# Moving VectorE's image statistics behind the softmax maximum in a fused attention and convolution kernel

### What is the reference?

```python
x = x + _L0_conv_ref(_gn(x), W_qkv, b_qkv, W_proj, b_proj)   # channel attention, 8 heads of 32 channels
x = x + _L1_conv_ref(_gn(x), codebook, bias)                 # depthwise 7x7 convolution

def _gn(v, G=32, eps=1e-05):          # group norm
    m, s = mean and variance of each of the 32 groups
    return (v - m) / sqrt(s + eps)

# _L0_conv_ref
p = einsum('oc,bchw->bohw', W_qkv, embedx) + b_qkv
att = softmax(einsum('bhdn,bhen->bhde', p, p) * hw ** -0.5)
out = einsum('oc,bchw->bohw', W_proj, einsum('bhde,bhen->bhdn', att, p)) + b_proj
```

### Which lines change?

GpSimd's folds wait for the negated maximum instead of the bias products. On VectorE the batch sums of image i+2 move from before the softmax to behind the maximum, the group sums to behind the attention weights (`att`), and `image_norm` to behind the first half of the Gram copy (`half_gram`) and the attention products with their sum.

```diff
             with pool.Fori(1, B // 2 - 1) as it:
                 for u in range(2):
                     i = it * 2 + u
-                    pool.wait_ge(bias_ready, i + 1)
+                    pool.wait_ge(nmax_ready, i + 1)
                     fold(i - 2, u)
                     power(i + 2)
                     parts(i + 2, u)
...
                 ins.then_inc(bias_ready, 1)
-                if further and not only(i, 0):
-                    dve.wait_ge(x_loaded[far], loads_until(cycle, turn, 2) * 16)
-                    sums = image_sums(far, QUARTERS)
                 dve.wait_ge(s_done, i + 1)
                 dve.wait_ge(bias_ready, i + 1)
                 soft.start(i)
...
                 if further and not only(i, 0):
-                    group_stats(i + 2, sums)
+                    dve.wait_ge(x_loaded[far], loads_until(cycle, turn, 2) * 16)
+                    sums = image_sums(far, QUARTERS[0:])
                 dve.wait_ge(exp_done, i * 2 + 2)
                 soft.link(V.reciprocal(srec, ssum))
...
                 if only(i, 0):
                     dve.wait_ge(x_loaded[2], 16)
                     group_stats(2, image_sums(2, QUARTERS))
-                if further:
-                    image_norm(i + 2, far)
+                if further and not only(i, 0):
+                    group_stats(i + 2, sums)
                 if more:
                     half_gram(i + 1, 0)
...
                 V.tensor_reduce(aw, w_att, AX.X, ALU.add).then_inc(aw_ready, 1)
+                if further:
+                    image_norm(i + 2, far)
                 if more:
                     half_gram(i + 1, 1)
```

### Where does the old version spend its time?

The page is one execution under the profiler, slowest core; times in us unless marked ns, Lnnn a source line. Parts: engine busy times, 40 slices in busy tenths (PEclk is TensorE's granted clock), DMA queues, the critical chain, the costliest instruction groups (busy, mean ns, idle before and its releaser), DMA issues.

```text
span 493.0 us, 10114 instructions
## 1 busy us (share of the span) xinstructions
PE 458.0 (93%) x3176; PEld 398.8 (81%) x3176; DVE 424.2 (86%) x1102; ACT 335.0 (68%) x824; POOL 171.1 (35%) x181
## 2 busy tenths in 40 slices
PE   1879999999999799999999989899999999999994
PEld 1667777877787587778777879899999999999994
DVE  4878888988898788889887675899999999999894
ACT  1356766676667468656876467778888888888850
POOL 3210144325432431444145158324333342516120
PEclk9999999999999899999999999999999999999999
DMA  7655385646664644565424010262717253434445
GB/s 242 190 92 90 102 180 114 127 125 150 118 139 99 161 85 120 136 139 117 122 50 86 17 23 13 46 164 72 207 52 209 77 157 112 122 117 117 119 142 135
DMA packets 115339, 57.74 MB, mean 117 GB/s; under 512 B 74546, under 2 KB 109054, under 8 KB 115294
## 3 DMA queue, kind: packets, MB, share of 16 engines
q1 hardware_dynamic: 115308, 57.37, 47.2%
HBM read 24.69 MB, written 17.05 MB: 85 GB/s over the span
## 4 chain that ended last, share of the span: by engine, by line
PE 45%; DVE 20%; ACT 14%; POOL 8%; issue 8%; DMA 2%; SPq 1%; POOLq 0%; DVEq 0%; ACTq 0%
PE bank L1078 12%; PE bank L1080 11%; PE bank L1079 10%; POOL band L453 6%; ACT band L534 5%; ACT yT L528 4%; PE bank L980 3%; DVE band L735 3%; DVE bn L691 3%; DVE bias L799 2%; PE bank L925 2%; PE bank L1022 2%; POOL columns_room L430 2%; PE bank L1030 2%; PE bank L936 1%
## 5 line engine op out<-in xcount | busy, mean ns | idle before, releaser
L552 ACT ACTIVATE band<-bank,edge 128x192 f32<-128x192 f32 x488 | 154.1, 531 | 31.6 <-PE bank L1080 26.2
L1078 PE MATMUL bank<-yT,band 128*128 (+1 forms) x512 | 104.1, 285 | 1.4 <-DVE nt_room L896 1.4
L504 POOL TENSOR_TENSOR yT<-yT,soft_room 128x2048 f32 (+3 forms) x20 | 66.7, 3343 | 105.5 <-DMA soft_room<-shift_rows 104.8
L1080 PE MATMUL bank<-yT,band 128*128 (+1 forms) x512 | 99.0, 275 | 0.0
L453 POOL TENSOR_TENSOR band<-band 128x1024 f32<-128x1024 f32 (+2 forms) x45 | 61.8, 1374 | 100.2 <-ACT band L575 51.3
L1079 PE MATMUL bank<-yT,band 128*128 (+1 forms) x512 | 95.6, 268 | 0.0
L980 PE MATMUL bank<-nt_room,yT 128*128 128x256 f32 x384 | 86.8, 379 | 0.0
L1078 PEld LDWEIGHTS bank<-yT,band 128*128 128x128 f32 x512 | 77.5, 191 | 3.2 <-issue 1.7
L980 PEld LDWEIGHTS bank<-nt_room,yT 128*128 128x128 f32 x384 | 72.0, 190 | 9.3
L1080 PEld LDWEIGHTS bank<-yT,band 128*128 128x128 f32 x512 | 77.7, 192 | 0.0
L1079 PEld LDWEIGHTS bank<-yT,band 128*128 128x128 f32 x512 | 77.7, 192 | 0.0
(11 more groups left out here) (113 smaller groups left out, 641.9 us busy)
## 6 DMA issues: line engine op xcount, KB each, us to landing
out<-yT SPq DMA_DIRECT2D x15, 1024.0 KB, 5.9
yT<-in_x SPq DMA_DIRECT2D x11, 1024.0 KB, 5.5
band<-in_x SPq DMA_DIRECT2D x4, 1024.0 KB, 5.4
weights<-table_rows SPq DMA_DIRECT2D x16, 256.0 KB, 3.4
soft_room<-shift_rows SPq DMA_DIRECT2D x16, 128.0 KB, 6.3
yT<-in_x SPq DMA_DIRECT2D x2, 512.0 KB, 4.2
out<-yT SPq DMA_DIRECT2D x2, 512.0 KB, 3.8
band<-band SPq DMA_TRANSPOSE x30, 4.6
```

Of the source, the lines that this page charges most:

```text
L504: return pool.tensor_tensor(own, own, shifts[:, u, chans, images].rearrange("p c b -> p b c").unsqueeze(3) .to_broadcast([P, images.stop - ...
L552: ins = nc.scalar.activation(dst, src, ACT.Copy, scale=keep)
L1078: T.matmul(dst[:, c, :, :], band[:, par, CB + ch, :], src, start=True, stop=False)
L1080: ins = T.matmul(dst[:, c, :, 0:HG - 1], band[:, par, ch, :], src[:, :, 1:HG], start=False, stop=True)
```

### How fast was the old version?

| | |
|---|---|
| time, median of 3 runs | 496.51 us (496.45 to 497.06) |
| profiled execution, its own time | 494.79 us |
| its span | 493.0 us |
| TensorE matmul busy | 458.0 us (93%) |
| VectorE busy | 424.2 us (86%) |
| ScalarE busy | 335.0 us (68%) |
| GpSimd busy | 171.1 us (35%) |
| chain that ended last | PE 45%, DVE 20%, ACT 14%, POOL 8%, issue 8% |

### What happened to the run time?

Slower: a run takes 4.8% more time than it did.

The changed kernel takes 519.0 us (518.58 to 522.82) against 496.48 us, a ratio of 1.0485 with a 95% interval of 1.0445 to 1.0525: slower by 22.5 us. The profiled executions have spans of 517.0 and 493.0 us.

What follows compares the result with a forecast made beforehand. VectorE's nearly full round per image, closed through ScalarE behind the mean, was taken as the bound; 10 x 1.2 + 3 x 0.4 = 13 us of delay gave 509 us, range 502 to 513.

Steps and rivals of the forecast that it cites:

- The round closes through the mean: Attention stage: ScalarE's pieces follow VectorE's mean of image i+2 without a gap, so a later mean delays the next round equally.
- The fold: GpSimd's folds in the attention stage: 4.3 us long, started about 2 us later, still ending before the power is due.
- The weights: Attention weights on VectorE: about 1.8 us sooner without the batch sums ahead of them, but the next round doesn't wait for those.
- The order: VectorE ahead of image_norm: 1.61 us of added operations fill a 0.55 us wait; mean 1.1 to 1.3 us later.
- the thirteen images with the new order of statistics: Attention-stage images counted in the sum: ten at 1.2 us and three at 0.4 us, 13 us together.
- The three rounds behind a turn of the loop: Rounds where ScalarE took up the image 0.76 us after the mean; earlier softmax removes that wait, leaving some 0.4 us each.
- The way to the other side: In six rounds stretched by a loop turn, TensorE's attention products come 1.8 us sooner: 490 us; chance of faster 0.09.

### Why was the prediction wrong?

The forecast was 509 us with a range of 502 to 513; 519.0 us was measured. The direction and the path were right; the sum put GpSimd's folds at nothing and left out image 0's round.

**The main cause.** The time of a round (VectorE's work from one image to the next) is set by when VectorE writes the mean of the image after next, and the change makes it 1.47 us later in an ordinary round, by two causes. One is the order on VectorE, 13.65 us: with GpSimd's folds cut to an eighth, which leaves nothing beside the scaling, the changed kernel took 507.53 us and the kernel before 493.88. The other is GpSimd's full fold, the remaining 9 us of the 22.5: it now runs while VectorE scales the attention weights, and the second scaling takes 1.07 us instead of 0.28.

**The round closes through the mean (right).** The prediction said that ScalarE's pieces follow the mean without a gap, so that a later mean delays the next round by as much. The mean went from 10.56 to 12.03 us into the round, and the round from 16.45 to 17.92: 1.47 us each.

**The fold (the step that failed).** The prediction put the folds at nothing, and checked them only against who waits for them: 4.3 us long, started 2 us later, over before the power is due. That was true; the power starts 1.22 us after the fold's end. It did not ask what VectorE does meanwhile. The weights, expected 1.8 us sooner, came 1.2 us sooner, the rest being the longer scaling, 0.79 us. With the short folds nine of the twelve rounds with a fold are 0.65 to 0.80 us shorter, and the three with late scores (below) 1.5 us, 11.25 us in all; the kernel before lost 1.9 us to its own folds, at the addition of the transposed scores, which leaves 9.4 us. Released by the bias products instead, the fold holds that addition (1.78 us for 0.42), and that kernel took 529.25 us. With the group sums and `image_norm` in their old places, and only the batch sums behind the maximum, it holds two steps of the group sums (0.48 and 0.53 us for 0.19), and the time was 502.69 us against 495.10. A sign was in the trace of before: in each ordinary round the addition took 0.61 us and ran beside the fold, and where image 14 began a fold together with its softmax, 1.68 us.

The Trainium skill ("SBUF — State Buffer", section "Who interferes with whom") says that a VectorE instruction in a two-port mode, or with two inputs in SBUF against a GpSimd instruction that reads SBUF, takes turns with GpSimd: the one that issues first holds the shared pair of ports for the whole instruction, and the other is blocked until its end. The trace agrees in when the held operations end: the second scaling was issued 0.04 us behind a fold part and ended 0.08 us after it, in each of the twelve rounds; the held addition, with two inputs in SBUF, ended 0.28 us after its part. No row shows the mode of the scaling, which reads one tile. The same section says that an instruction with at most one input in SBUF, outside those modes, is left alone; the batch sums, which read one tile, took 0.676 us in the median in both kernels, where they run beside the fold, and 0.677 with the changed kernel's folds cut short.

**The order (near in sum by luck, mis-sized in its parts).** Three operations (the first half of the Gram copy, the products and their sum, 1.61 us) were to delay the mean, less the 0.55 us of waiting for the power that they fill, by some 1.1 to 1.3 us in a round (the difference itself is 1.06), 13 us in all. With the short folds it is 0.82 us in each of the twelve rounds of images 2 to 13, 9.85 us. That the order still cost 13.65 us is due to the rounds of images 0 and 1, 4.85 us, while 0.7 us were gained behind the twelve (in the profiled executions, which are 14.0 us apart). Only 0.31 of the 0.82 us comes from `image_norm` standing behind those operations: with it put back alone the twelve rounds gained 3.72 us and the kernel took 513.11 us. It would have waited 1.13 us for the power in any case. The other 0.5 us is, by difference, the group sums behind the weights: before, the scaling ran in the wait for the power, now it stands ahead of the variance. In the traces with short folds image 6's variance comes 0.61 us later (8.29 us into the round for 7.68). No run undid that alone without the fold's effect.

**Images 0 and 1 (image 0 not in the sum).** The prediction counted the thirteen images with the new order of statistics. But `image_norm` moves in image 0's step as well, behind a Gram copy that VectorE there waits 3.19 us for, so image 0's round is 2.9 us longer (22.24 to 25.10). Among profiles taken together it was 27.91 us in the changed kernel with short folds, 25.08 with `image_norm` back and 25.06 in the kernel before with short folds: with `image_norm` back, the loss there was gone. Image 1's round, counted like the others, lost 2.24 us (16.01 to 18.25) without any fold: its scores are late too, and the Gram copy ahead of `image_norm` waits 0.54 us there.

**The three rounds behind a turn of the loop.** These were to cost 0.4 us each. In the trace of before, only image 8's round had ScalarE late behind the mean; there the cost was 0.19 us (17.77 to 17.96). The others paid in full. The way to the other side that the prediction named, 490 us because the sooner weights shorten the rounds that a turn stretches, didn't show: image 7's round, the longest before, went from 18.46 to 20.55 us.

**Late scores (not in the sum).** In the rounds of images 5, 9 and 12 the softmax began 2.4 us into the round instead of 1.7, and those rounds are 0.3 to 0.7 us longer than their neighbours; image 1's began as late. Some 2.1 us of the fold's share are these three rounds. The windows and the timeline of the changed kernel ahead of image 5's round (the windows: us, busy time of PE, PEld, DVE, ACT and POOL, the granted clock as a share of full speed, DMA share, GB/s):

```profile
112.00:116.00 4.00, 1.97 (x21) 1.61 (x20) 2.19 (x13) 2.92 (x4) 0.99 (x5) 1.00 0.00 0
116.00:120.00 4.00, 4.00 (x13) 3.17 (x11) 3.65 (x9) 2.30 (x4) 0.00 (x0) 0.57 0.33 64
```

```profile
114.97 2.68 PE L998 MATMUL bank<-weights,band 128*128 128x256 f32 x8 [2.03 <-DVE band L749]
...
117.45 2.93 PE L980 MATMUL bank<-nt_room,yT 128*128 128x256 f32 x8
...
121.31 0.42 DVE L805 TENSOR_TENSOR soft_room<-bank,bias 128x256 f32<-128x256 f32 x1 [0.80 <-PE bank L1008]
```

TensorE's granted clock is down to 0.57 of full speed (2.4 GHz) as a mean of 116 to 120 us, so it was at the lower level, 1.2 GHz, for most of them. The first matmuls of the scores' chain (L998) and those that TensorE has ahead of its last (L980) take 2.68 and 2.93 us, where in image 6's round they took 1.99 and 1.89, and VectorE waits 0.80 us for the scores. TensorE had waited 2.03 us for the late Gram copy just ahead of it. All four late rounds began 2.7 to 2.9 us after the granted clock had fallen to 0.50. With the short folds the clock didn't fall in the rounds of images 2 to 13, and the scores were late in none of them.

### What carries over to other kernels?

When operations of VectorE move, ask of each what GpSimd does at its new place, not only who waits for whom: a signal that releases GpSimd earlier or later also chooses which VectorE operations it will hold up. Move the result that closes the loop forward, never back for a result that nobody waits for; here the maximum came 2.5 us sooner and was worth nothing. A wait that VectorE has anyway (1.1 us for the power) is a place for work; filling it with other work, while the work that stood there moves ahead of what the wait is for, gains nothing.

### What did the runs show of the hardware?

A held VectorE operation is told from its neighbour of the same form: of two equal scalings, one took 0.28 and the other 1.07 us beside the same fold. It is also told by its end, which lay at the same distance behind the end of a part of the fold each time: 0.08 us for the scaling, 0.28 for the addition of 256 columns, 0.02 for the negation, 0.04 to 0.05 for the two group sums. Even operations of 32 columns a partition are held (0.19 to 0.53 us), and so is the negation of two columns (0.17 to 0.43 us beside the fold). TensorE's clock fell in the stage of the changed kernel behind a wait of 2.03 us, but waits alone don't settle it. For the late Gram copies TensorE waited, in the rounds of images 2 to 13 together, 17.2 us with the short folds, where its granted clock never fell; 18.9 us with `image_norm` put back, where it fell twice; 20.1 us in the changed kernel, where it fell three times; and 21.4 us with the folds on the bias products, where it fell five times. In the kernel before there was no such wait in these rounds, and yet the clock fell once, within a wait of 2.72 us for the attention weights in image 8's round. What sets it stays open.
